# A graph layer on one core: the preparation of edges and weights moved into the first node stage, and the mixing stage's head put in another order

## The diff under test

The preparation block is gone. Its code becomes functions which VectorE calls behind single tiles of the first node stage: the words behind tiles 1 and 3, one take behind each of tiles 4 to 19, the rest of the takes behind tile 20, the classes and table places behind tiles 21 to 36. The weights are loaded on ScalarE's DMA queue, and TensorE mixes them before its first tile. The histogram and the scatters begin at pair 19 of the tiles instead of pair 0, with 9 columns per pair in place of 5. The degree loop, once ahead of the first tile, comes behind the last turned tile. The attention weights are loaded in the mixing stage, their largest exponent is found in its first body and they are split in its last. At the mixing stage's head the first two `h1` loads are issued before all else, and the column scale is worked out before the long reciprocal of the roots. The loops over tiles are partly unrolled for this (`over_pairs`).

```diff
+        self.take_pair = 2
+        self.take_pairs = 8
+        self.takes_beside = 2 * self.take_pairs
+        self.class_tile = 2 * (self.take_pair + self.take_pairs)
+        self.hist_pair = self.class_tile // 2 + 9
+        self.hist_most = -(-self.wide // (self.tiles // 2 - 2 - self.hist_pair))
...
+def over_pairs(eng, plan, lag, step, loops):
+    turns = plan.tiles // 2
+    def turn(i, k):
+        for u in range(2):
+            def at(l):
+                back, slot = divmod(u - l, 2)
+                if k is None and not 0 <= i + back < turns:
+                    return None
+                return i + back, slot
+            step(at, k, i * 2 + u if k is None else None)
+    done = 0
+    for k, (first, last) in enumerate(loops):
+        for i in range(done, first):
+            turn(i, None)
+        with eng.Fori(first, last) as i:
+            turn(i, k)
+        done = last
+    for i in range(done, (plan.tiles - 1 + lag) // 2 + 1):
+        turn(i, None)
...
-            per_pair = -(-WIDTH // (NT // 2 - 1))
+            per_pair = plan.hist_most
...
+                take_loop = (3, plan.take_pair + plan.take_pairs)
+                hist_loop = (plan.hist_pair + 3, plan.hist_pair + plan.hist_full)
...
@@ scalar @@
+                    for o, w in ((w1_n, w1), (w2_n, w2), (wg_n, w_gcn)):
+                        act.dma_start(o[:, :, :], halves(w)).then_inc(weights_loaded, 16)
...
+                    for b, w in enumerate((w1_t, wg_t)):
+                        act.wait_ge(weights_turned, b + 1)
+                        nc.scalar.activation(w[:, :, :].rearrange("p a b -> p (a b)"), turn_ps[0][:, b * TILE:(b + 1) * TILE], ACT.Copy).then_inc(weights_copied, 1)
+                    act.wait_ge(mixed, 1)
...
@@ tensor @@
+                        if s == plan.degree_step:
+                            count_all()
...
+                    pe.wait_ge(weights_loaded, 16 * 7)
+                    pe.wait_ge(const_ready, const_of_ident)
...
+                    pe.wait_ge(weights_copied, 4)
+                    over_pairs(pe, plan, 3, step, (take_loop, hist_loop))
...
@@ vector @@
+                    def take(n):
+                        half = COLS // 2
+                        for h in two:
+                            hold(dve, replaced, n * 2 + (h + 1))
+                            v.max(out=best[h][:, :], in_=words[:, h * half:(h + 1) * half]).then_inc(best_ready, 1)
+                        for h in two:
+                            hold(dve, best_ready, n * 2 + (h + 1))
+                            here = words[:, h * half:(h + 1) * half]
+                            v.tensor_copy(found[:, bass.ds(n * TAKEN + h * SLOTS, SLOTS)], best[h][:, :].bitcast(I32))
+                            v.match_replace(out=here, in_to_replace=best[h][:, :], in_values=here, imm_value=NONE).then_inc(replaced, 1)
...
+                    def beside_tile(tile):
+                        at = tile - plan.class_tile
+                        if tile == 1:
+                            pack_words()
+                        elif tile == 3:
+                            close_words()
+                        elif 0 <= tile - 2 * plan.take_pair < plan.takes_beside:
+                            take(tile - 2 * plan.take_pair)
+                        elif at == 0:
+                            take_rest()
+                        elif at == 1:
+                            decode_words()
...
+                        elif at == 16:
+                            close_same()
...
                             row_moments(v, dve, hold, xb[u], stats[u], moments[u], stats_ready[u], moments_ready[u], i)
-                            one_hots(i, u)
+                            if counts_in(i, k):
+                                one_hots(i, u)
...
+                        if at(0) is not None:
+                            i, u = at(0)
+                            if k == 0:
+                                take(i * 2 + (u - 2 * plan.take_pair))
+                            elif k is None:
+                                beside_tile(i * 2 + u)
+                        if s == plan.degree_step:
+                            count_all()
...
@@ mixing stage, sync @@
+                    for u in two:
+                        load_h1(0, u)
                     sp.wait_ge(root_t_ready, 1)
...
+                    for i, (w, b) in enumerate(((wq, bq), (wk, bk), (wv, bv))):
+                        sp.dma_start(w_qkv[:, :, i * D:(i + 1) * D], w.rearrange("(c p) n -> p c n", p=P)).then_inc(qkv_loaded, 16)
...
@@ mixing stage, scalar @@
+                    nc.scalar.activation(bn_scale[:, :], bn_moments[:, :, 1], ACT.Sqrt, bias=eps_col[:, 0:1]).then_inc(roots_ready, 1)
                     nc.scalar.activation(roots[:, :], dinv[:, :], ACT.Sqrt, bias=one_col[:, 0:1]).then_inc(roots_ready, 1)
-                    nc.scalar.activation(bn_scale[:, :], bn_moments[:, :, 1], ACT.Sqrt, bias=eps_col[:, 0:1]).then_inc(roots_ready, 1)
...
@@ mixing stage, vector @@
-                    dve.wait_ge(roots_ready, 2)
-                    v.reciprocal(dinv[:, :], roots[:, :]).then_inc(b_chain, 1)
+                    dve.wait_ge(roots_ready, 1)
                     v.reciprocal(bn_scale[:, :], bn_scale[:, :]).then_inc(b_chain, 1)
...
+                    dve.wait_ge(roots_ready, 2)
+                    v.reciprocal(dinv[:, :], roots[:, :]).then_inc(b_chain, 1)
...
+                            if isinstance(b, int) and b == 0 and t == 3:
+                                find_peak()
+                            if isinstance(b, int) and b == plan.bodies - 1:
+                                split_weights(t)
```

More of the change, by code:

```diff
@@ L79, in __init__ @@
         self.most_beside = min(self.bodies, 15) - 1
+        self.take_pair = 2
+        self.take_pairs = 8
+        self.takes_beside = 2 * self.take_pairs
+        self.most_extra = max(1, self.most_takes - self.takes_beside)
+        self.class_tile = 2 * (self.take_pair + self.take_pairs)
+        self.hist_pair = self.class_tile // 2 + 9
+        self.hist_most = -(-self.wide // (self.tiles // 2 - 2 - self.hist_pair))
+        self.hist_full = self.wide // self.hist_most
+        self.degree_step = self.tiles + 2
+        assert self.takes_beside * TAKEN >= self.wide and self.hist_full > 4
         assert self.bodies >= 3
@@ L693, in build @@
-        end_part()
         with ExitStack() as part:
@@ new lines, in build @@
+            apart = sb("apart", [P, COLS], where=prep)
+            same = sb("same", [P, COLS], where=prep)
+            node_of = sb("node_of", [P, COLS], where=prep)
+            ones = sb("ones", [P, COLS], where=prep)
+            same_up = sb("same_up", [P, COLS], where=prep)
+            same_count = sb("same_count", [P, 1], F16, where=prep)
+            same_base = sb("same_base", [P, 1], where=prep)
+            irregular = sb("irregular", [P, 2], where=prep)
+            spread = sb("spread", [P, 1], where=prep)
@@ new lines, in build @@
+            same_ready = sem("same_ready")
+            same_summed = sem("same_summed")
+            irregular_ready = sem("irregular_ready")
+            irregular_summed = sem("irregular_summed")
+            first_i = sb("first_i", [P, 1], I32, where=prep)
+            most = sb("most", [P, 1], where=prep)
+            rounds_f = sb("rounds_f", [P, 4], where=prep)
+            pads_ready = sem("pads_ready")
+            edges_loaded = sem("edges_loaded")
+            const_ready = sem("const_ready")
@@ new lines, in build @@
+            raising = sem("prep_raising")
+            mixed = sem("weights_mixed")
+            chain = sem("prep_chain")
+            counted = sem("edges_counted")
+            most_ready = sem("most_ready")
+            vchain = sem("prep_vector_chain")
+            best = [sb(f"edge_best{h}", [P, SLOTS], where=prep) for h in range(2)]
+            half_count = sb("half_count", [P, 2], where=prep)
+            half_most = sb("half_most", [P, 1], where=prep)
+            best_ready = sem("edge_best_ready")
@@ new lines, in build @@
+            replaced = sem("edge_replaced")
+            classes = range(CLASSES)
+            total_edges = sb("total_edges", [P, 1], where=prep)
+            by_dst = sb("by_dst", [P, 5, WIDTH], I32, where=prep)
+            by_dst_f = sb("by_dst_f", [P, 5, WIDTH], where=prep)
+            pair_i = sb("pair_i", [P, WIDTH], I32, where=prep)
+            pair_f = sb("pair_f", [P, 2, WIDTH], where=prep)
+            present = sb("dst_present", [P, WIDTH], where=prep)
+            source = sb("dst_source", [P, WIDTH], where=prep)
@@ new lines, in build @@
+            class_seen = sb("class_seen", [P, CLASSES, subtiles], F16, where=prep)
+            dst_chain = sem("dst_chain")
+            class_ready = sem("class_ready")
+            class_summed = sem("class_summed")
+            weights_loaded = sem("weights_loaded")
+            out_loaded = sem("w_out_loaded")
+            weights_turned = sem("weights_turned")
```

(206 more changed lines are left out.)

651 lines of the change are left out of this document (241 added, 410 removed).

## What the kernel has to compute

```python
h = relu(layernorm(x))                       # 50000 x 256
h1 = h @ w1.T + b1
h = relu((h1 - mean(h1, 0)) * rsqrt(var(h1, 0) + eps) * gamma + beta)   # over all nodes
xw = (h @ w2.T + b2) @ w_gcn.T
deg = segment_sum(1, dst) + 1                # self loops added
x = x + segment_sum(xw[src] * rsqrt(deg[src] * deg[dst]), dst) + b_gcn
# then the second layer: layernorm, relu, q/k/v, softmax over the edges of a row, Wo
```

## Baseline

| | |
|---|---|
| time, median of 3 runs | 3474.29 us (3470.56 to 3478.68) |
| the profiled execution's own time | 3475.62 us |
| its span in the profile | 3473.8 us |
| busy, share of the span | TensorE 89%, VectorE 81%, ScalarE 72%, GpSimd 56% |
| preparation block, from the span's start | 0 to about 104 us |
| first node stage | about 104 to 641 us |
| mixing stage | from about 641 us |

### Profiler output for the unedited kernel

One profiled execution on the slowest core, in us unless ns is written; L12 is line 12 of the kernel. 1 busy time (PEld: TensorE's weight loads), 2 busy tenths in 40 slices (PEclk: granted clock), 3 DMA queues, 4 the chain that ended last, 5 costly groups with the idle time before them and its releaser, 6 DMA issues. The chain is left out here.

```text
span 3473.8 us, 80788 instructions
## 1 busy us (share of the span) xinstructions
PE 3100.1 (89%) x20244; PEld 2497.5 (72%) x20244; DVE 2814.7 (81%) x7373; ACT 2500.9 (72%) x7074; POOL 1947.6 (56%) x1668
## 2 busy tenths in 40 slices
PE   1699999699998479999999999994899999999999
PEld 0355555477776368787887878883799999999998
DVE  8788888578787458888888888884888888888887
ACT  0588888589896757777776777762677777777776
POOL 0344444055555277777777777763555555555553
PEclk6799999899999879999999999997999999999999
DMA  1355555488886768888888888875677777777774
GB/s 34 135 201 204 200 205 200 156 301 308 298 308 228 258 232 298 305 293 299 298 300 303 294 300 297 302 272 185 207 251 255 260 244 257 261 248 254 256 253 155
DMA packets 335629, 861.22 MB, mean 248 GB/s; under 512 B 98483, under 2 KB 152922, under 8 KB 323018
## 3 DMA queue, kind: packets, MB, share of 16 engines
q1 hardware_dynamic: 241082, 678.75, 54.9%
q0 software_dynamic: 66256, 78.94, 7.8%
q10 hardware_dynamic: 28224, 102.77, 7.3%
HBM read 521.95 MB, written 416.52 MB: 270 GB/s over the span
## 5 line engine op out<-in xcount | busy, mean ns | idle before, releaser
L1693 PE MATMUL c_qkv_ps<-w_qkv_hi,c_ht_hi 128*128 128x256 f16 x2352 | 642.2, 273 | 0.0
L1693 PE MATMUL c_qkv_ps<-w_qkv_lo,c_ht_hi 128*128 128x256 f16 x2352 | 642.2, 273 | 0.0
L1693 PE MATMUL c_qkv_ps<-w_qkv_hi,c_ht_lo 128*128 128x256 f16 x2352 | 642.1, 273 | 0.0
L2126 ACT ACTIVATE e_mine<-e_mine,e_attention 128x32 f32<-128x32 f32 x2352 | 518.6, 308 | 36.0 <-issue 20.6
L2073 POOL DMA_INDIRECT e_kv<-kv_table,e_near x392 | 402.8, 1028 | 113.3 <-issue 101.7
L1563 POOL DMA_INDIRECT c_got<-y_table,c_near x392 | 394.9, 1007 | 109.7 <-issue 90.2
L2162 PE MATMUL e_out_ps<-w_out,e_mean_t 128*128 128x256 f32 x1568 | 392.8, 380 | 0.0
L792 POOL DMA_INDIRECT dst_slots<-dst_word,dst_goal x240 | 236.7, 986 | 268.7 <-ACT a_hn L828 190.5
L2065 POOL TENSOR_TENSOR e_kv<-e_kv,e_part_of 128x1024 f32<-128x1024 f32 x98 | 187.0, 1908 | 352.9 <-DVE e_part_of L2395 352.9
L862 PE MATMUL a_h_ps<-a_ht,w_t 128*128 128x512 f32 x784 | 361.9, 604 | 25.2 <-ACT h L810 21.7
L1333 POOL DMA_INDIRECT src_slots<-staged_word,staged_goal x240 | 233.2, 972 | 257.7 <-DVE sort_lane_hot L1220 126.0
(11 more groups left out here) (432 smaller groups left out, 7792.5 us busy)
## 6 DMA issues: line engine op xcount, KB each, us to landing
kv_table<-c_kv SPq DMA_DIRECT2D x98, 1024.0 KB
h_table<-h ACTq DMA_DIRECT2D x98, 512.0 KB
h<-h_table SPq DMA_DIRECT2D x98, 512.0 KB
y_table<-y_out ACTq DMA_DIRECT2D x98, 512.0 KB
agg_table<-agg_out SPq DMA_DIRECT2D x98, 512.0 KB
c_agg<-agg_table SPq DMA_DIRECT2D x98, 512.0 KB
x_table<-c_x SPq DMA_DIRECT2D x98, 512.0 KB
q_table<-c_q SPq DMA_DIRECT2D x98, 512.0 KB
```

The source lines that it names most:

```text
L1693: last = nc.tensor.matmul(qkv_ps[n][:, j * D:(j + 1) * D], h[u][:, kc, j * P:(j + 1) * P], wt[:, kc, n * D:(n + 1) * D], start=m == 0, sto ...
L2126: last = nc.scalar.activation(of_head, of_head, ACT.Copy, scale=attention[u][:, j, h, 0:1])
```

## Timing with the edit

The kernel now needs 4.6% more time.

The kernel with the change took 3639.05 us (median of 9 runs, 3612.26 to 3644.86) against 3473.94 us before: a ratio of 1.046, 95% interval 1.0435 to 1.0485. It is 165 us slower, where 26 us faster was forecast. Its profiled execution took 3643.0 us, its span is 3641.2 us.

A forecast was written before the change was run, and what follows sets the result against it. It took TensorE, busy 479 of 504 us, to set the node tile's period, with VectorE busy 418 us. The terms -80 + 41 + 22 - 9 gave -26 us: 3448 us, range 3412 to 3475.

The forecast's parts named there:

- the shorter front: Ahead of the node stage: tiles flow from an estimated 25 us on, so about 80 us go from the front.
- the preparation beside tiles: About 38 node tiles carry some 72 us of VectorE's preparation work: 239 us against 198, plus 41 us.
- the denser histogram: Node tiles with 240 columns in 27 pairs instead of 48: at 5.6 us a tile, 54 tiles lose 22 us.
- the mixing stage's head: h1 load goes first, column scale no longer waits for the long reciprocal: first product about 9 us earlier.
- The feared way to slower: VectorE's chains in the tiles cost a further microsecond in each of about 90 tiles: 3535 us; slower had chance 0.12.

## Afterwards

### Why the prediction was wrong

**The main cause.** The change issues GpSimd's scatters of edge words, 240 of them, 9 per pair of node tiles instead of 5. One takes 1.28 us, so 9 need 11.5 us, as long as a pair of tiles (10.4 us before, about 11 after): GpSimd no longer pauses. In each unbroken run of mostly 18 scatters TensorE and ScalarE stood still, mostly for 14 to 16 us; VectorE built the one-hots that it could and then waited as well. Between the 39th and the last product of the stage this cost 210 us (529 us with scatters, 319 us with them left out). The kernel before with nothing changed but 9 scatters per pair took 3674.4 us instead of 3474.8; the changed kernel with all scatters left out took 3425.3 us, with all scatters issued, but in runs of at most 5, it had no stall in its tiles. Even so it took 3520.9 us, as the last scatters then kept the stage open 90 us longer.

**The step that failed.** The sum had four terms: -80 us for the shorter front, +41 us for the preparation beside tiles, +22 us for the denser histogram, -9 us for the mixing stage's head. It had no term for the scatters, though they were pressed into as few tiles as the histogram; they cost 210 us. The prediction does not mention GpSimd, which was busy 46% of the node stage before. What should have been compared is its need in a pair, 9 x 1.28 us, with the pair's length; that alone showed that its pauses of about 4 us would go. How much their loss would cost was in no row of the trace of before.

**The four terms were sized well.** From the same products in the traces: the first product came at 42.2 us instead of 126.0 (-83.8); the 38 tiles with the preparation took 231.5 us instead of 199.1 (+32.4); the 59 behind them 318.8 us without any scatters instead of 306.0 (+12.8); the moments came 8.9 instead of 18.5 us ahead of the first mixing product (-9.6). The histogram's +22 was not far off either: with scatters beside it in runs of 4 or 5, near the runs of 5 of the kernel before, the 59 tiles took 326.8 us (+20.8).

**A gain given back.** The mixing stage takes 6.9 us longer from first to last product. Its third load of `h1` now waits in SyncE's queue behind seven loads of attention weights and the stores of the roots, and ScalarE waited 10.8 us for it. That made the third tile's product only 1.2 us later, the ninth tile's was 4.7 us late, and what added the rest is not shown. Part of the 6.9 us is variation between traces: in four kernels with the new head the stage took 520.1 to 523.5 us, in four with the old one 516.3 to 519.5. Of the 9.6 us some 3 to 6 are so left.

**The sum of it.** -83.8 + 32.4 + 12.8 + 210.3 - 9.6 + 6.9 - 1.6 (all later stages) = 167.4 us, the difference of the two profiled spans.

**The feared way to slower** was longer waits of VectorE's chains in every tile. It didn't come: without the scatters TensorE is busy 97% of the last 59 tiles.

**What stays open.** The trace shows late increments of semaphores: the increment of a product's last matmul arrived 16 us after the matmul, soon after the run of scatters had ended, while a store and a load issued in that time had moved their bytes within 3.3 us. Which path the scatters fill is not shown. Runs of 4 or 5 with pauses of 2 to 4 us had no stall, runs of 9 with 2 to 3 us had stalls of up to 10 us, runs of 7 in twos under 2 us apart mostly had stalls of 2 to 5 us. That fits something that fills during a run and drains in a pause, but this is argued, not shown. The mean pace over the stage does not decide it: the changed kernel issued 230 scatters in 529 us, the kernel before 138 in 306. But whether the length of a run counts, or the pace over some tens of us, no experiment separated, since the longer runs also left shorter pauses in a pair. GpSimd's being busy as such was tried: with a scratch tile cleared after each scatter the kernel took 3541.4 us and TensorE had no gap over 4 us, though pauses of mostly 2.5 to 3.2 us remained and the scatters came 1.9 us apart.

The Trainium skill's page "SBUF — State Buffer", section "SBUF: two separate sides", says that VectorE and GpSimd lock one port pair against each other and that TensorE and ScalarE don't wait there. With GpSimd clearing a scratch tile after each scatter the trace is in line with the first: one-hots of 357 ns took 586 in the mean. The stall is another matter: ScalarE waited 14.65 us in it, for an increment of TensorE that came 16 us late. The Trainium skill's page "DMA: Bandwidth & Descriptors", section "Anatomy of one DMA — SWDGE (gpsimd) path", gives a fixed cost of about 2 us per such DMA. The traces are near it: where GpSimd waited for a run to land, it waited 2.3 us in the mean (22 waits, longest 3.3) ahead of each pair's 9 scatters, and 2.6 us (50 waits, longest 4.0) ahead of each tile's 4 or 5.

### What to carry to other kernels

When a stage is compressed, each engine that works beside it needs its own line in the sum: its work per tile against the tile's new length, not its share of busy time before. A stream of small scatters from GpSimd is to be paced, with few in a row and pauses of some us, and begun early enough; waiting for each 4 or 5 to land is a pause that paces itself, but moves the rest behind the last tile (here 90 us). Neither way of pacing made the changed kernel faster than the one before (3520 us against 3474). A stall in which TensorE and ScalarE stop and start together, while a third engine outside the critical chain works through it in the timeline, is looked for in that engine.

### What was unexpected of the hardware

Unbroken indirect DMAs from GpSimd, each of 128 single words and 1.28 us apart, delayed semaphore increments of TensorE by up to 16 us, and some of VectorE by 3 to 4.5 us, with DMA engines busy only 33% of the stretch. The effect has a dose: in the kernel before, 7 per pair of tiles cost 104 us and 9 per pair 200 us (one run each) over its 5 per pair, which brought no stall.
